# Macaron layer on one core: a batch copy, row loads, the expert loop and a weight split moved to other places

**Profile.** How to read it: one execution, slowest core, us unless ns; L and a number is a source line. 1 busy time by engine, 2 the same in 40 slices (tenths; PEclk the granted TensorE clock), 3 DMA queues, 4 the chain that set the end, 5 groups by cost and what they waited for, 6 DMA issues and landing times. The chain is left out here.

```text
span 1727.8 us, 58474 instructions
## 1 busy us (share of the span) xinstructions
PE 1151.6 (67%) x20996; PEld 949.3 (55%) x20997; DVE 1051.3 (61%) x2771; ACT 831.3 (48%) x1964; POOL 482.7 (28%) x487
## 2 busy tenths in 40 slices
PE   0029893088888888600778888899996992088870
PEld 0027772077777777500456666666775992067750
DVE  1224442379999999658967987995542562244433
ACT  0114441056666666400567777787885551044430
POOL 0240003323333333430524334453330222500006
PEclk9999997599999999855699999999998996599995
DMA  8722224434444444326588698687775998422126
GB/s 269 212 91 68 67 67 115 136 125 160 158 166 152 164 160 166 123 110 221 166 255 271 182 293 268 185 241 231 204 205 123 301 335 244 130 62 66 63 72 176
DMA packets 213902, 293.80 MB, mean 170 GB/s; under 512 B 39091, under 2 KB 157491, under 8 KB 213043
## 3 DMA queue, kind: packets, MB, share of 16 engines
q1 hardware_dynamic: 184178, 252.34, 47.5%
q10 hardware_dynamic: 23488, 23.63, 4.2%
q0 software_dynamic: 6144, 16.79, 3.2%
HBM read 143.21 MB, written 122.19 MB: 154 GB/s over the span
## 5 line engine op out<-in xcount | busy, mean ns | idle before, releaser
L886 POOL TENSOR_TENSOR a_kbd<-a_kqt,const_mask_sb 128x1024 f32<-128x1024 f32 x64 | 125.7, 1964 | 286.1 <-ACT a_kqt L790 286.1
L1388 POOL TENSOR_TENSOR c_kv<-c_qkv_in,c_rec_in 128x256 f32<-128x256 f32 x128 | 108.2, 865 | 344.1 <-DMA c_rec_in<-records 343.2
L551 POOL DMA_INDIRECT fc_y<-slot_results,pos_gather x64 | 62.0, 969 | 361.9 <-PEq L71 343.0
L1096 PE MATMUL c_ps_s<-c_ybd,c_state 128*16 128x128 f32 x4096 | 136.5, 289 | 35.5 <-issue 16.3
L863 DVE TENSOR_TENSOR a_kbd<-a_kqt,const_mask_sb 128x1024 f32<-128x1024 f32 x64 | 147.8, 2309 | 9.7 <-ACT a_kqt L790 9.7
L1096 PEld LDWEIGHTS c_ps_s<-c_ybd,c_state 128*16 128x16 f32 x4096 | 116.0, 102 | 52.8 <-issue 46.5
L401 PE MATMUL fe_psx<-const_ident_sb,fe_xs 128*128 128x128 f32 x160 | 31.9, 283 | 159.5 <-DMA fe_xs<-slot_rows 159.5
L467 ACT ACTIVATE fe_h<-fe_psh 128x512 f32<-128x512 f32 x160 | 86.8, 595 | 96.8 <-PE fe_psh L423 96.8
L1058 PE MATMUL c_ps_wwt<-c_tbd,c_kv 64*32 64x64 f32 x4096 | 57.8, 233 | 103.6 <-DVE c_tbd L1236 95.2
L735 PE MATMUL a_ps_g<-a_kbd,a_kqt 128*32 128x128 f32 x2048 | 74.0, 283 | 70.5 <-issue 29.1
L1084 PE MATMUL c_ps_y<-c_kabd,c_wu 64*32 64x128 f32 x4096 | 119.1, 287 | 1.3 <-issue 1.3
(11 more groups left out here) (146 smaller groups left out, 3009.1 us busy)
## 6 DMA issues: line engine op xcount, KB each, us to landing
c_ybd<-c_y_sb SPq DMA_DIRECT2D x256, 128.0 KB
c_qkv_in<-projections SPq DMA_DIRECT2D x64, 384.0 KB, 3.4
c_rec_in<-records SPq DMA_DIRECT2D x64, 296.0 KB, 3.8
projections<-a_proj SPq DMA_DIRECT2D x64, 256.0 KB, 2.7
projections<-a_tok SPq DMA_DIRECT2D x64, 256.0 KB, 2.1
chunk_products<-a_gram SPq DMA_DIRECT2D x64, 256.0 KB, 2.2
records<-c_record ACTq DMA_DIRECT2D x16, 672.0 KB
fe_xs<-slot_rows SPq DMA_DIRECT2D x80, 128.0 KB, 2.0
```

The source lines that it names most:

```text
L886: pool.tensor_tensor(kbd[:, t.p, 1].rearrange("p h (b t) -> p h b t", b=B), kqt[:, t.p, B:2 * B, 0].unsqueeze(1).broadcast_to([P, HALF, B, ...
L1096: last = pe.matmul(ps_s[m * QUAD:m * QUAD + HD, b], state[:, t.p, b, m], ybd[:, t.p, :, m, b], start=True, stop=True)
L1388: return pool.tensor_tensor(dst, src, factor.unsqueeze(2).broadcast_to([P, H, HD]), ALU.mult)
```

**Timings so far.**

| | us |
|---|---|
| median of three runs (lowest, highest) | 1726.36 (1717.13, 1729.59) |
| profiled execution: own time, span | 1729.63, 1727.8 |
| last vector operation of the routing starts | 43.12 |
| first scatter issued, last one issued (first half step) | 50.40, 109.11 |
| first expert loop: first and last TensorE operation | 117.24, 275.40 |
| first combination: first gather issued, last sum starts | 280.88, 324.11 |
| second scatter: first and last issue | 1448.89, 1507.15 |

**Reference program.**

```python
def ffn(x, expert_weights, expert_indices, w1_A, w1_B, w2_A, w2_B):   # on x[:2]
    order = jnp.argsort(flat_e, stable=True)
    tok = order // top_k
    xr = x.reshape(T, hs)[tok]
    for e in range(E):
        mask = (bin_ids == e).astype(xr.dtype)[:, None]
        h = gelu(xr @ w1A[e].T @ w1B[e])
        out = out + mask * (h @ w2A[e].T @ w2B[e])
    return zeros.at[tok].add(flat_w[order][:, None] * out)

x = x + 0.5 * ffn(layernorm(x), ...)
x = x + attention(layernorm(x), Wq, Wk, Wv, Wa, ba, Wb, bb, Wg, Wo, g_norm)
x = x + 0.5 * ffn(layernorm(x), ...)
```

**Patch.** The copy of the six batches is issued by ScalarE at the start of the first expert loop. In the scatter all sixteen row tiles have buffers of their own, and their loads are issued ahead of the expert weights. In the loop TensorE takes the second up product last, ScalarE the copy of x ahead of the output, VectorE the copy of h1 ahead of the weights of the second down product. The projection weights are loaded behind the first four row loads of the first combination, and their split is done by ScalarE and VectorE behind its last tiles. Both calls of the scatter and of the loop have the new order.

```diff
 def scatter_programs(nc, ctx, name, src, c, rt):
-    xt = ctx.enter_context(nc.sbuf_tensor(f"{name}_x", [P, 4, D], F32))
+    xt = ctx.enter_context(nc.sbuf_tensor(f"{name}_x", [P, TT, D], F32))
...
     def scatter_sync(sp, i):
-        if i >= 4:
-            sp.wait_ge(norm_ready, i - 3)
-        sp.dma_start(xt[:, i % 4], src_t[i]).then_inc(row_in[i % 4], 16)
+        sp.dma_start(xt[:, i], src_t[i]).then_inc(row_in[i], 16)
...
@@ ffn_experts
             @block.sync
             def _(sp):
-                for i in range(4):
+                for i in range(TT):
                     scatter_sync(sp, i)
                 sp.dma_start(w1a[:].rearrange("p k e r -> p k (e r)"), w1a_t.rearrange("(k p) n -> p k n", p=P)).then_inc(loaded, 16)
...
-                for i in range(4, TT):
-                    scatter_sync(sp, i)
                 sp.wait_ge(loaded, 16 * 6)
...
                 def iteration(t):
                     sk.do(first_up, t)
                     sk.do(second_down, t.plus(-1))
-                    sk.do(lambda u: second_up(u, expert(pe, u)), t.plus(-2))
                     sk.do(first_down, t.plus(1))
                     sk.do(transpose_x, t.plus(2))
+                    sk.do(lambda u: second_up(u, expert(pe, u)), t.plus(-2))
...
             @block.scalar
             def _(act):
                 sk = Skew(act, SLOT_TILES)
+                if beside is not None:
+                    beside(act)
...
                     sk.do(lambda v: gelu(v, 1), t)
+                    sk.do(x_copy, t.plus(2))
                     sk.do(y_out, t.plus(-2))
-                    sk.do(x_copy, t.plus(2))
...
                     sk.do(y1_copy, t.plus(-1))
+                    sk.do(h1_copy, t.plus(1))
                     sk.do(take_2a, t.plus(1))
-                    sk.do(h1_copy, t.plus(1))
                     sk.do(take_1a, t.plus(3))
...
@@ ffn_combine
                 sp.dma_start(xt[:, i % nb], src_t[i]).then_inc(x_in[i % nb], 16)
+                if i == nb - 1 and beside is not None:
+                    beside[0](sp)
...
                                          ALU.mult, ALU.add).then_inc(summed, 1)
+                if i >= TT - KT and beside is not None:
+                    beside[2](dve, i - TT + KT)
...
                 act.dma_start(dst_t[i], xt[:, i % nb]).then_inc(stored[i % nb], 16)
+                if TT - 2 - KT <= i < TT - 2 and beside is not None:
+                    beside[1](act, i - TT + 2 + KT)
...
+def projection_weights(nc, ctx, w):
+
+    raw = ctx.enter_context(nc.sbuf_tensor("a_raw", [P, KT, PROJ], F32))
+    w_h = ctx.enter_context(nc.sbuf_tensor("a_w_h", [P, KT, PROJ], F32R))
+    w_l = ctx.enter_context(nc.sbuf_tensor("a_w_l", [P, KT, PROJ], F32R))
+    wraw, wh, wl = (ctx.semaphore("a_" + n) for n in ("wraw", "wh", "wl"))
+
+    def load(sp):
+        col = 0
+        for a in w:
+            n = a.shape[1]
+            sp.dma_start(raw[:, :, col:col + n], a.rearrange("(k p) n -> p k n", p=P)).then_inc(wraw, 16)
+            col += n
+
+    def high(act, k):
+        act.wait_ge(wraw, 16 * len(w))
+        act.activation(w_h[:, k], raw[:, k], ACT.Copy).then_inc(wh, 1)
+
+    def low(dve, k):
+        dve.wait_ge(wraw, 16 * len(w))
+        dve.wait_ge(wh, k + 1)
+        dve.tensor_tensor(w_l[:, k], raw[:, k], w_h[:, k].bitcast(F32), ALU.subtract).then_inc(wl, 1)
+        dve.wait_ge(wl, k + 1)
+
+    return (w_h, w_l), (load, high, low)
...
-        with nc.Block() as block:
-            @block.sync
-            def _(sp):
-                col = 0
-                for a in w:
-                    n = a.shape[1]
-                    sp.dma_start(raw[:, :, col:col + n], a.rearrange("(k p) n -> p k n", p=P)).then_inc(wraw, 16)
-                    col += n
...
@@ layer
-                sp.dma_start(x1.rearrange("(n b) d -> n b d", b=B)[:, FFN_BATCHES:B],
-                             x.rearrange("(n b) d -> n b d", b=B)[:, FFN_BATCHES:B]).then_inc(copied, 16)
                 sp.wait_ge(consts_in, 16 * len(consts))
+
+        def copy_rest(act):
+            act.dma_start(x1.rearrange("(n b) d -> n b d", b=B)[:, FFN_BATCHES:B],
+                          x.rearrange("(n b) d -> n b d", b=B)[:, FFN_BATCHES:B]).then_inc(copied, 16)
...
-        ffn_experts(nc, "fe1", x, expert_w, consts, slots)
-        ffn_combine(nc, "fc1", x, x1, consts, slots)
...
+        ffn_experts(nc, "fe1", x, expert_w, consts, slots, copy_rest)
+        with Stage(nc) as ctx:
+            split_w, beside = projection_weights(nc, ctx, [t[n] for n in ("wk", "wq", "wv", "wg", "wa", "wb")])
+            ffn_combine(nc, "fc1", x, x1, consts, slots, beside)
...
+            project(nc, x1, split_w, consts, scratch)
```

More of the change, by code:

```diff
@@ L237, in scatter_programs @@
     rs = ctx.enter_context(nc.sbuf_tensor(f"{name}_rs", [P, 4], F32))
[L238 to L241, removed]
     var_ready = ctx.semaphore(f"{name}_var")
@@ L249, in scatter_programs @@
     out3 = ctx.semaphore(f"{name}_out3")
-    row_in, row_out = [in0, in1, in2, in3], [out0, out1, out2, out3]
+    row_in = [ctx.semaphore(f"{name}_in{i}") for i in range(TT)]
+    row_out = [out0, out1, out2, out3]
     src_t = ffn_rows(src)
     def scatter_sync(sp, i):
-        if i >= 4:
-            sp.wait_ge(norm_ready, i - 3)
-        sp.dma_start(xt[:, i % 4], src_t[i]).then_inc(row_in[i % 4], 16)
+        sp.dma_start(xt[:, i], src_t[i]).then_inc(row_in[i], 16)
     def scatter_scalar(act, i):
@@ L271, in moments @@
         def moments(i):
-            dve.wait_ge(row_in[i % 4], 16 * (i // 4 + 1))
+            dve.wait_ge(row_in[i], 16)
             if i >= 4:
                 dve.wait_ge(var_ready, i - 3)
-            then(dve.bn_stats(st[:, i % 4], xt[:, i % 4]))
+            then(dve.bn_stats(st[:, i % 4], xt[:, i]))
             dve.bn_aggr(mv[:, i % 4], st[:, i % 4]).then_inc(var_ready, 1)
@@ L282, in normalise @@
                 dve.wait_ge(row_out[i % 4], 32 * (i // 4))
-            dve.tensor_scalar(xn[:, i % 4], xt[:, i % 4], mv[:, i % 4, 0:1], rs[:, i % 4:i % 4 + 1],
+            dve.tensor_scalar(xn[:, i % 4], xt[:, i], mv[:, i % 4, 0:1], rs[:, i % 4:i % 4 + 1],
                               ALU.subtract, ALU.mult).then_inc(norm_ready, 1)
@@ L306, in scatter_programs, with ffn_experts @@
     return scatter_sync, scatter_scalar, scatter_vector, scatter_gpsimd
-def ffn_experts(nc, name, src, w, c, rt):
+def ffn_experts(nc, name, src, w, c, rt, beside=None):
     w1a_t, w1b_d, w2a_t, w2b_d = w
@@ L515, in iteration, with ffn_combine @@
                     sk.do(y1_copy, t.plus(-1))
+                    sk.do(h1_copy, t.plus(1))
                     sk.do(take_2a, t.plus(1))
-                    sk.do(h1_copy, t.plus(1))
                     sk.do(take_1a, t.plus(3))
                 sk.run(iteration, -3, PEELED, SLOT_TILES + 2)
-def ffn_combine(nc, name, src, dst, c, rt):
+def ffn_combine(nc, name, src, dst, c, rt, beside=None):
     nb = 4
@@ L602, in tile_rows, with project @@
     return bass.ds(t.j, 1)
-def project(nc, x, w, c, d):
+def projection_weights(nc, ctx, w):
[18 more added lines that the diff above has]
+    return (w_h, w_l), (load, high, low)
+def project(nc, x, split_w, c, d):
     with Stage(nc) as ctx:
@@ L612, in pb @@
             return ctx.enter_context(nc.psum_tensor("a_" + name, shape, F32))
-        raw = sb("raw", [P, KT, PROJ])
-        w_h, w_l = sb("w_h", [P, KT, PROJ], F32R), sb("w_l", [P, KT, PROJ], F32R)
+        w_h, w_l = split_w
         xt, xn = sb("xt", [P, 2, D]), sb("xn", [P, 2, D])
@@ L628, in project @@
         ps_t, ps_g = pb("ps_t", [P, 2, 2, P]), pb("ps_g", [P, 2, 512])
-        wraw, wh, wl = (ctx.semaphore("a_" + n) for n in ("wraw", "wh", "wl"))
-        with nc.Block() as block:
-            @block.sync
-            def _(sp):
-                col = 0
-                for a in w:
-                    n = a.shape[1]
-                    sp.dma_start(raw[:, :, col:col + n], a.rearrange("(k p) n -> p k n", p=P)).then_inc(wraw, 16)
-                    col += n
[L640 to L650, removed]
         names = ["p0", "p1", "p2", "c0", "c1", "c2", "vg0", "vg1", "x0", "x1", "mv", "sd", "rs", "cl", "chain", "xn", "xt", "xh", "xl", "sq", "ss", "nrm", "rn", "unit",
@@ L1633, in _ @@
                     sp.dma_start(consts[k][:], t["const_" + k]).then_inc(consts_in, 16)
-                sp.dma_start(x1.rearrange("(n b) d -> n b d", b=B)[:, FFN_BATCHES:B],
-                             x.rearrange("(n b) d -> n b d", b=B)[:, FFN_BATCHES:B]).then_inc(copied, 16)
                 sp.wait_ge(consts_in, 16 * len(consts))
+        def copy_rest(act):
+            act.dma_start(x1.rearrange("(n b) d -> n b d", b=B)[:, FFN_BATCHES:B],
+                          x.rearrange("(n b) d -> n b d", b=B)[:, FFN_BATCHES:B]).then_inc(copied, 16)
         expert_w = (t["w1a_t"], t["w1b"], t["w2a_t"], t["w2b"])
         routing(nc, t["expert_indices"], t["expert_weights"], consts, slots)
```

(11 more changed lines are left out.)

**After the run.** Run time went down by 5.5%.

The changed kernel takes 1629.80 us, median of four runs (1629.08 to 1634.22), against 1726.82 us for the kernel before (1717.13 to 1729.59): ratio 0.9451, 95% interval 0.9427 to 0.9475, or 97 us less. The profiled execution took 1629.53 us, its span is 1627.8 us.

A forecast was written before the change was run, and what follows sets the result against it. The prediction took the kernel as barrier-closed stages on one core, each stage's own limit counting in full: 18 + 36 + 25 + 10 - 3 = 86 us off 1726.4, giving 1640 us, range 1618 to 1668 us.

The forecast's parts named there:

- The start: Routing's first vector operation: no longer waits for expert weights held behind the 6,144 KB copy; 18 us saved.
- The clearing of the slot rows: Kernel start: becomes the later end once the vector chain starts near 12 us, leaving 18 us saved.
- The scatters: Both scatters: rows ahead of the weights remove GpSimd's gaps of 19.57 and 19.25 us; 18 us each, 36 in all.
- The projection weights: Step into the projection: 11.0 us of loading and splitting move beside the combination, paced by GpSimd's gathers; 10 us saved.
- The loop's order: Expert loop, twice 40 tiles: second up product fills TensorE's wait before the up product; at most 32 us, 25 taken.
- The register load: Expert loop: stands ahead of the moved up product, so 25 us is taken instead of at most 32.
- the late copy of h1: Expert loop: h1 copy starts only after the down product, so TensorE waits 0.47 us before the up product.
- The copy beside the first loop: First expert loop: the moved copy competes with row loads; 3 us lost.
- The strongest way that was named to a slower kernel: Scatters, first loop: copy and weights slow row transfers, register load adds 0.5 us a tile; about 1750 us, slower 0.02.

**Why the total was forecast well, and which steps of it missed.**

Measured were 97 us less, forecast 86 us. The main cause, and the largest part, is two removed waits of GpSimd. In each half step twelve of sixteen row loads lay behind the experts' matrices on one queue, and the scatters stood still for 19.57 and 19.25 us. With the rows ahead of these matrices, and nothing else changed, the kernel took 1687.4 us instead of 1725.6 (38.2 us less), and the 32 scatters went from 58.7 and 58.3 us to 39.6 and 39.5 us. The new order of the expert loop on three engines comes next: alone 1691.6 us, 34.1 us less. The copy of the six batches, moved alone, gave 1714.3 us, 11.4 us less.

Point by point:

- **The start, forecast 18 us.** Right: the first scatter is issued at 31.53 us instead of 50.40 us, 18.9 us sooner, and with the copy moved alone at 31.55 us: the small load of the routing's weights no longer waits behind the 6,144 KB copy. The clearing of the slot rows, forecast to become the later end, moved its last bytes at about 24.5 us instead of 43.7 us. In both traces that is within 0.6 us of the start of the routing's last vector operation (24.04 and 43.12 us), for the clearing too had been issued behind the copy (from 29.79 us, now from 11.16 us); so both ends came 19 us sooner.
- **The scatters, forecast 36 us.** Right: 19.3 and 18.9 us in the traces, 38.2 us with this change alone.
- **The projection weights, forecast 10 us.** By the traces right: 11.1 us less between the last sum and the first row load, 0.5 us given back in the combination. No run has this move alone. But in five runs that each hold one other part of the change, or a piece of one, the step took 14.95 to 15.27 us, and only the two traces with the weights moved show 4.04 us.
- **The loop's order, forecast 25 us, at most 32.** Too small, and its mechanism was half of the truth. Each tile goes through two pairs of products, down to rank 64 and up again; h1 is the result of the first down product and y1 that of the second, each copied by VectorE for the up product behind it. The forecast took TensorE's idle time ahead of the first up product, 0.4 us a tile, as the whole hole. That idle time is counted from the modelled end of the transpose ahead of it, 0.38 us long in the timeline. Start to start the hole is larger: from the transpose to the up product were 0.85 us before (205.25 - 204.40), and the transpose needs 0.22 us where another product follows it (219.28 - 219.06). An iteration went from 3.95 us (the next one 3.86) to 3.41 us, some 0.5 us less, and the second loop from 160.0 to 140.3 us. The Trainium skill says in "Perfetto Trace Analysis", section "Tensor Engine Instruction (MATMUL, LD_WEIGHTS)", that the end the profiler reports on this engine is estimated from the instruction's size; the trace agrees, with 0.38 us listed and 0.22 us to the next start. The register load, for which the forecast took 7 us off, shows no idle time in that iteration: the moved product starts 0.22 us behind the transpose.
- **Which engine's order does it.** The forecast gave the gain to the second up product, moved into the hole on TensorE, and read the late copy of h1 as a wait for the down product. With that move alone the second loop took 159.97 us, as before (160.03). With VectorE's part alone, h1 copied ahead of the weights of the second down product, it took 154.14 us; with all three engines' new orders 141.01 us. The kernel before shows why, in its first loop on VectorE and TensorE:

```profile
199.77 0.29 DVE L511 COPY fe_y<-fe_psc 128x128 f32<-128x128 f32 x1 [0.47 <-PE fe_psc L435]
200.62 0.43 DVE L501 COPY fe_cur2a<-fe_w2a 128x512 f32 x1 [0.56 <-issue]
200.96 0.28 DVE L506 COPY fe_h<-fe_psa 128x128 f32<-128x128 f32 x1
...
201.30 1.16 PE L423 MATMUL fe_psh<-fe_h,fe_cur1b 64*128 64x128 f32 x16 [0.36 <-DVE fe_h L506]
```

  The h1 copy (L506) has no idle time ahead of it: it comes straight behind VectorE's own copy of weights (L501), and not out of a wait for the down product. From the y1 copy (L511) to the up product (L423) are 1.53 us, and with TensorE's move alone 1.54 us (202.15 - 200.61): in both this chain on VectorE set the up product. So the forecast's step named the second limit and missed the first. With VectorE's part alone h1 does wait for the down product (0.41 us idle), and what the other two engines' orders add to it, 13.1 us in the second loop, comes on top. Which of the two adds it was not separated. In the trace with TensorE's move alone ScalarE's copy of x, still behind the output, started at 202.17 us and took 0.38 us, and the down product that needs it came at 204.26 us, so there ScalarE's order held nothing up.
- **The copy beside the first loop, forecast 3 us lost.** Too small. Against the second loop, which has no copy, the first of the changed kernel is 12.1 us longer (152.37 - 140.25); the copy moved alone made the first loop 8.1 us longer, and a second copy of the same size added 9.3 us more. While the copy runs the DMA engines are full (share 0.96 and 1.00, against about 0.25 afterwards), a row load takes 8.0 us from issue to landing (median of the first seven) against 2.0 us in the second loop, and TensorE waits for rows:

```profile
79.23 0.69 PE L394 MATMUL fe_psx<-const_ident_sb,fe_xs 128*128 128x128 f32 x2 [63.30 <-DMA fe_xs<-slot_rows]
...
87.65 0.69 PE L394 MATMUL fe_psx<-const_ident_sb,fe_xs 128*128 128x128 f32 x2 [6.03 <-DMA fe_xs<-slot_rows]
88.27 2.08 PE L416 MATMUL fe_psh<-fe_h,fe_cur1b 64*128 64x128 f32 x16
...
97.69 0.50 PE L394 MATMUL fe_psx<-const_ident_sb,fe_xs 128*128 128x128 f32 x2 [3.11 <-DMA fe_xs<-slot_rows]
```

  In this timeline of TensorE the bracket gives the idle time and the row load that ended it. The first is the wait for the loop's start; the two inside the loop add up to 9.1 us (6.03 + 3.11), most of the 10.4 us by which this loop is longer than the first loop of the kernel with the new order alone (152.37 - 141.96), which has no such wait. With the copy moved alone they add up to 7.7 us of the 8.1 us lost. In the steady loop a row load is issued about 6.4 us ahead of its transpose (at 212.65 us for the one at 219.06), which covers 2 us but not 8. "DMA: Bandwidth & Descriptors" of the Trainium skill, section "Issuing engines are not separate DMA queues", says that transfers from any engine run on the same 16 DMA engines and interleave; the trace agrees, for the copy was on ScalarE's queue and the rows on SyncE's, and the row loads took four times as long.
- **Two misses that met.** The loop and the copy together were forecast at 22 us (25 - 3) and came to 25.6 us in the traces (5.8 + 19.8). Apart, the order was worth 35.2 us where the forecast had 25, and the copy cost about 10.4 us where it had 3. That two misses of 10 and 7 us nearly cancel is luck. Of the 14 us between the forecast and the 100.0 us of the two traces, 7.4 us are the attention's.
- **The attention, no term of the forecast.** It was 7.4 us shorter (1109.65 to 1102.29 us). In five traces with the copy at its old place it took 1104.4 to 1109.7 us, in three with the copy moved 1100.1 to 1102.3 us. Of the 7.4 us 5.4 us lie ahead of its output stage (whose weights are loaded 988.62 us behind the first row load of the projection before, 983.24 us after), and the kernel with the row loads of the scatter moved alone has that part short too, 982.15 us, with the copy at its old place. The change doesn't touch this code beyond the weight split, and no run here tells whether the place of the copy or the scatter of executions does it; this part stays open.

The strongest way that was named to a slower kernel, rows and scatters starved by the copy and the weights, happened for the loop's first 20 us only; the scatters kept their pace of 1.27 us beside the weight loads, and an iteration got shorter with the register load in it.

**What to carry to other kernels.**

On a queue that works in order of issue, look at what stands ahead of the transfer that something waits for: small loads that gate a long chain of work go first, and bulk that nobody awaits goes to a stretch where the DMA engines are idle, but not to a stage's first microseconds, when its own first loads have no lead. In a software pipeline over several engines, reorder the consumer and the producer together: in this loop the room made on TensorE was worth nothing while VectorE, which should use it, had another operation ahead. Measure a loop by the distance between two starts of the same operation, not by the idle column of an engine whose ends are modelled.

**What was not expected of the hardware.**

- The scatters kept their pace of 1.27 us although the transfers' landing slowed: in the changed kernel's first 100 us the median from issue to landing was 6.0 us, against 2.5 us in the first 120 us before.
- In the changed kernel the granted clock fell a little after TensorE had waited for rows. It was 0.95 and 0.88 in the windows at 89 and 99 us and 1.00 again at 109 us, a mix of the two levels 1.2 and 2.4 GHz; with two copies it was 0.88, 0.78 and 0.83 from 99 to 129 us. With the copy moved alone TensorE waited for rows as well, and the clock stayed at 1.00 through the loop's first 50 us, while the loop still lost 8.1 us. So the lower clock isn't needed for the loss; in the changed kernel it may be a part of it, which no run separates from the waits.
